# Context attention with one and with eight heads: turned scores computed directly, sums by a product with ones

## What was changed

The second block is written anew. A unit is now two batches (one head) or four heads of one batch (eight heads). Scores are still formed with queries on the partitions, but only for their maxima, which VectorE writes as columns of MC; TensorE turns MC and ScalarE copies it, negated, to MT. The scores are then formed a second time with the keys on the partitions, and a further product in the same accumulation (a broadcast column of the identity against MT) subtracts each query's maximum. One ScalarE instruction makes a unit's exponentials, which need no turning; products with V give the output with channels on the partitions, and products with ones give the sums, repeated over the partitions. VectorE takes the reciprocal of the sums and writes the product into AT. The copies Qc, Kc, the turns of probabilities and outputs and their copies are gone, and the loops over batches are unrolled. Of the lines removed only the buffers are shown.

```diff
+        if wide:
+            units = [[(0, 2 * u, [(slice(0, P), 0), (slice(0, P), 1)]), (2, 2 * u + 1, [(slice(0, P), 0), (slice(0, P), 1)])]
+                     for u in range(B // 2)]
+        else:
+            units = [[(2 * i + j, b, [(slice(hd * i, hd * (i + 1)), 2 * half + j)]) for j in range(2) for i in range(2)]
+                     for b in range(B) for half in range(2)]
+        NU = len(units)
+        PB = 1 if wide else 2
         with ExitStack() as part:
-            Qc = sb("Qc", [P, 2, G, SEQ], F32, part)
-            Kc = sb("Kc", [P, 2, G, KTOK], F32, part)
-            Pr = sb("Pr", [P, 2, NH, SC], F32, part)
-            PT = sb("PT", [P, 2, NH, NS, P], F32, part)
-            mx = sb("mx", [P, 2, NH, 2], F32, part)
-            nm = sb("nm", [P, 2, NH, 2], F32, part)
-            rs = sb("rs", [P, 2, 2, heads], F32, part)
-            rr = sb("rr", [P, 2, 2, heads], F32, part)
-            A = sb("A", [P, 2, DV], F32, part)
...
+            MC = sb("MC", [P, 2, 2, P], F32, part)
+            MT = sb("MT", [P, 2, SEQ], F32, part)
+            PT = sb("PT", [P, 2, 2, PB * SEQ], F32, part)
+            DN = sb("DN", [P, 2 * SEQ], F32, part)
+            ones = sb("ones", [P, P], F32, part)
...
+                    nc.gpsimd.memset(ones[:, :], 1.0).then_inc(s["mt_copied"].sem, 1)
...
+                    def scores(u):
+                        if u:
+                            pe.wait_ge(s["mx_done"].sem, s["mx_done"].at(u))
                         for qt in range(2):
+                            for r, b, parts in units[u]:
+                                q0 = b * SEQ + qt * P
+                                col = (r % 2 * 2 + qt) * CTX
+                                for k, (rows, g) in enumerate(parts):
+                                    mm = nc.tensor.matmul(ps[:, r // 2, col:col + CTX], Q[rows, g, q0:q0 + P], K[rows, g, key_cols(b)],
+                                                          start=(k == 0), stop=(k == len(parts) - 1), skip_group_check=True)
+                        mm.then_inc(s["sc_done"].sem, 1)
+                    def maxima(u):
+                        pe.wait_ge(s["mx_done"].sem, s["mx_done"].at(u + 1))
+                        if u:
+                            pe.wait_ge(s["mt_copied"].sem, s["mt_copied"].at(u + 1))
+                        for qt in range(2):
+                            mm = nc.tensor.transpose(ps[:, 7, qt * P:(qt + 1) * P], MC[:, u % 2, qt, :], c.ident)
+                        mm.then_inc(s["mt_done"].sem, 1)
+                    def turned_scores(u):
+                        if u:
+                            pe.wait_ge(s["ex_done"].sem, s["ex_done"].at(u))
+                        pe.wait_ge(s["mt_copied"].sem, s["mt_copied"].at(u + 2))
+                        for j in range(PB):
+                            heads_j = [x for x in units[u] if x[0] % 2 == j]
+                            for k in range(len(heads_j[0][2])):
+                                for r, b, parts in heads_j:
+                                    rows, g = parts[k]
+                                    nc.tensor.matmul(ps[0:CTX, 2 + r // 2, j * SEQ:(j + 1) * SEQ], K[rows, g, key_cols(b)],
+                                                     Q[rows, g, b * SEQ:(b + 1) * SEQ], start=(k == 0), stop=False, skip_group_check=True)
+                            for r, b, parts in heads_j:
+                                mm = nc.tensor.matmul(ps[0:CTX, 2 + r // 2, j * SEQ:(j + 1) * SEQ], 
+                                                      c.ident[half_rows(r), 64 * (r // 2) + j:64 * (r // 2) + j + 1].broadcast_to([64, CTX]),
+                                                      MT[half_rows(r), u % 2, :], start=False, stop=True, skip_group_check=True)
+                        mm.then_inc(s["st_done"].sem, 1)
+                    def values(u):
+                        pe.wait_ge(s["ex_done"].sem, s["ex_done"].at(u + 1))
+                        if u:
+                            pe.wait_ge(s["at_done"].sem, s["at_done"].at(u))
+                        for r, b, parts in units[u]:
+                            i, j = r // 2, r % 2
+                            probs = PT[0:CTX, u % 2, i, j * SEQ:(j + 1) * SEQ]
+                            if wide:
+                                for o in range(DH):
+                                    nc.tensor.matmul(ps[:, 4 + o, i * SEQ:(i + 1) * SEQ], V[0:CTX, b, o * P:(o + 1) * P], probs,
+                                                     start=True, stop=True, skip_group_check=True)
+                            else:
+                                h = 2 * parts[0][1] + i
+                                nc.tensor.matmul(ps[hd * i:hd * (i + 1), 4, j * SEQ:(j + 1) * SEQ], V[0:CTX, b, h * hd:(h + 1) * hd],
+                                                 probs, start=True, stop=True, skip_group_check=True)
+                        for r, b, parts in units[u]:
+                            i, j = r // 2, r % 2
+                            probs = PT[0:CTX, u % 2, i, j * SEQ:(j + 1) * SEQ]
+                            if wide:
+                                mm = nc.tensor.matmul(ps[:, 6, i * SEQ:(i + 1) * SEQ], ones[0:CTX, :], probs,
+                                                      start=True, stop=True, skip_group_check=True)
+                            else:
+                                mm = nc.tensor.matmul(ps[hd * i:hd * (i + 1), 6, j * SEQ:(j + 1) * SEQ], ones[0:CTX, 0:hd],
+                                                      probs, start=True, stop=True, skip_group_check=True)
+                        mm.then_inc(s["av_done"].sem, 1)
+                    pe.wait_ge(s["mt_copied"].sem, s["mt_copied"].at(1))
+                    scores(0)
+                    maxima(0)
+                    scores(1)
+                    for u in range(NU):
+                        turned_scores(u)
+                        if u + 1 < NU:
+                            maxima(u + 1)
+                        if u + 2 < NU:
+                            scores(u + 2)
+                        if u:
+                            values(u - 1)
+                    values(NU - 1)
...
+                    def copy_maxima(u):
+                        act.wait_ge(s["mt_done"].sem, s["mt_done"].at(u + 1))
+                        if u >= 2:
+                            act.wait_ge(s["st_done"].sem, s["st_done"].at(u - 1))
+                        nc.scalar.activation(MT[:, u % 2, :], ps[:, 7, 0:SEQ], ACT.Copy, scale=-1.0).then_inc(s["mt_copied"].sem, 1)
+                    act.wait_ge(s["mt_copied"].sem, s["mt_copied"].at(1))
+                    copy_maxima(0)
+                    for u in range(NU):
+                        act.wait_ge(s["st_done"].sem, s["st_done"].at(u + 1))
+                        if u >= 2:
+                            act.wait_ge(s["av_done"].sem, s["av_done"].at(u - 1))
+                        nc.scalar.activation(PT[0:CTX, u % 2, :, :], ps[0:CTX, 2:4, 0:PB * SEQ], ACT.Exp, scale=scale)\
+                            .then_inc(s["ex_done"].sem, 1)
+                        if u + 1 < NU:
+                            copy_maxima(u + 1)
...
+                    link = Chain(dve, s["dve_chain"])
+                    link(nc.vector.memset(MC[:, :, :, :], 0.0))
+                    def largest(u):
+                        dve.wait_ge(s["sc_done"].sem, s["sc_done"].at(u + 1))
+                        if u >= 2:
+                            dve.wait_ge(s["mt_done"].sem, s["mt_done"].at(u - 1))
+                        own = MC[:, u % 2, :, :].rearrange("p q (i j) -> p i j q", i=2)[:, :, 0:PB, :]
+                        nc.vector.tensor_reduce(own, ps[:, 0:2, 0:PB * 2 * CTX].rearrange("p i (j q n) -> p i j q n", j=PB, n=CTX),
+                                                AX.X, ALU.max).then_inc(s["mx_done"].sem, 1)
+                    def divide(u):
+                        dve.wait_ge(s["av_done"].sem, s["av_done"].at(u + 1))
+                        link(nc.vector.reciprocal(DN[:, :], ps[:, 6, :]))
+                        r, b, parts = units[u][0]
+                        if wide:
+                            out = AT[:, :, b * SEQ:(b + 2) * SEQ]
+                            total = DN[:, :].unsqueeze(1).broadcast_to([P, DH, 2 * SEQ])
+                            nc.vector.tensor_tensor(out, ps[:, 4:6, :], total, ALU.mult).then_inc(s["at_done"].sem, 1)
                         else:
+                            g = parts[0][1]
+                            out = AT[:, g:g + 2, b * SEQ:(b + 1) * SEQ]
+                            nc.vector.tensor_tensor(out, ps[:, 4, :].rearrange("p (g q) -> p g q", g=2),
+                                                    DN[:, :].rearrange("p (g q) -> p g q", g=2), ALU.mult).then_inc(s["at_done"].sem, 1)
+                    for u in range(NU + 1):
+                        if u < NU:
+                            largest(u)
+                        if u >= 2:
```

(117 more changed lines are left out.)

## The program it belongs to

```python
def _L0_xattn_ref(image_features, text_features, Wq, bq, Wk, bk, Wv, bv):   # one head, 256 wide
    query = jnp.einsum('bqi,ih->bqh', image_features, Wq) + bq
    key = jnp.einsum('bkt,th->bkh', text_features, Wk) + bk
    value = jnp.einsum('bkt,th->bkh', text_features, Wv) + bv
    scores = jnp.einsum('bqh,bkh->bqk', query, key) * scale
    weights = jax.nn.softmax(scores, axis=-1)
    return jnp.einsum('bqk,bkh->bqh', weights, value)

def _L3_xattn_ref(x, context, Wq, Wk, Wv, Wo, bo):                          # eight heads of 64
    ...
    scores = jnp.einsum('bhid,bhjd->bhij', q, k) * scale
    attn = jax.nn.softmax(scores, axis=-1)
    out = jnp.einsum('bhij,bhjd->bhid', attn, v)
    out = out.transpose(0, 2, 1, 3).reshape(B, Sq, h * d)
    return out @ Wo + bo
```

## The kernel as it stood

| | us |
|---|---|
| median of 3 runs | 3707.92 (3701.3 to 3738.38) |
| profiled execution | 3716.71, span 3714.5 |
| PE busy | 2545.9 (69%) |
| DVE busy | 1784.1 (48%) |
| ACT busy | 970.0 (26%) |
| POOL busy | 900.3 (24%) |
| second block, one head | 272.9 to 308.1 |
| second block, eight heads | 3229.9 to 3393.4 |

### Profiler output for the unedited kernel

One profiled execution on the slowest core, in us unless ns is written; L12 is line 12 of the kernel. 1 busy time (PEld: TensorE's weight loads), 2 busy tenths in 40 slices (PEclk: granted clock), 3 DMA queues, 4 the chain that ended last, 5 costly groups with the idle time before them and its releaser, 6 DMA issues. The chain is left out here.

```text
span 3714.5 us, 39849 instructions
## 1 busy us (share of the span) xinstructions
PE 2545.9 (69%) x13803; PEld 1640.9 (44%) x13803; DVE 1784.1 (48%) x4647; ACT 970.0 (26%) x1991; POOL 900.3 (24%) x859
## 2 busy tenths in 40 slices
PE   6776499787766357167735647777777755888665
PEld 4534388354343146024412235556655543475222
DVE  4534000474465212338474754554645364233887
ACT  0223022103313112020412323333333332242323
POOL 1100100400000510610000036666666500000342
PEclk9997699799988678589965878788878787857767
DMA  6300254320211255340010052111112100000000
GB/s 153 111 8 20 102 194 146 78 52 17 52 35 28 75 163 170 91 91 3 22 57 0 0 135 51 47 50 47 49 46 56 35 23 0 23 0 0 0 0 23
DMA packets 116663, 209.29 MB, mean 56 GB/s; under 512 B 38439, under 2 KB 67879, under 8 KB 112912
## 3 DMA queue, kind: packets, MB, share of 16 engines
q1 hardware_dynamic: 63344, 102.69, 10.3%
q0 software_dynamic: 53152, 104.45, 9.7%
HBM read 240.40 MB, written 49.09 MB: 78 GB/s over the span
## 5 line engine op out<-in xcount | busy, mean ns | idle before, releaser
L2668 POOL DMA_INDIRECT L2f_G<-in_L2f_table,L2f_idx x512 | 523.5, 1023 | 329.3 <-issue 146.2
L2725 PE MATMUL psum<-L2f_G,L2f_diag 128*128 128x256 f32 x1024 | 315.1, 461 | 184.0 <-issue 114.5
L2725 PEld LDWEIGHTS psum<-L2f_G,L2f_diag 128*128 128x128 f32 x1024 | 231.9, 232 | 262.9 <-issue 147.3
L2903 DVE CUSTOM_DVE_ANT_0 L2f_junk<-L2f_G,L2f_X 128x256 bf16<-128x256 f32 x512 | 186.2, 420 | 29.5 <-issue 18.9
L2795 ACT ACTIVATE L2f_diag<-const,L2f_actd 128x128 f32<-128x128 f32 x528 | 161.2, 388 | 50.9 <-issue 30.2
L1624 PE MATMUL psum<-L3f_h,weights 128*128 128x512 f32 x128 | 102.3, 952 | 72.4 <-DVE L3f_h L1673 72.4
L989 PE MATMUL psum<-constb 128*128 128x256 bf16 x512 | 81.8, 285 | 96.1 <-ACT L1a_PT L1152 24.7
L2702 PE MATMUL psum<-xT,L2f_mw 128*128 128x256 f32 x512 | 126.2, 391 | 0.5 <-issue 0.5
L2358 POOL DMA_INDIRECT slots_x<-L1f_rows,L1f_put x64 | 61.6, 963 | 245.7 <-ACT L1f_rows L2400 226.5
L2922 DVE TENSOR_TENSOR L2f_acc<-psum,xT 128x256 f32<-128x256 f32 x16 | 6.8, 425 | 226.5 <-PE psum L2732 132.6
L1468 PE MATMUL psum<-L0f_xeT,L0f_we 128*128 128x256 f32 x480 | 107.8, 383 | 0.9 <-DVE L0f_xeT L1503 0.9
(11 more groups left out here) (668 smaller groups left out, 5514.2 us busy)
## 6 DMA issues: line engine op xcount, KB each, us to landing
L1f_we<-in_L1f_w SPq DMA_DIRECT2D x32, 384.0 KB, 3.6
slots_x<-zeros POOLq DMA_DIRECT2D x16, 512.0 KB, 11.7
L1f_xe<-slots_x SPq DMA_DIRECT2D x32, 256.0 KB, 3.8
slots_y<-L1f_ye SPq DMA_DIRECT2D x32, 256.0 KB, 2.3
L2f_G<-in_L2f_table,L2f_idx POOLq DMA_INDIRECT x512
L2x_wb<-in_L2x_w SPq DMA_DIRECT2D x1, 4096.0 KB, 12.1
L0f_xe<-slots_x SPq DMA_DIRECT2D x15, 256.0 KB, 8.7
slots_y<-L0f_ye SPq DMA_DIRECT2D x15, 256.0 KB, 9.1
```

What stands on the lines that cost most here:

```text
L2668: nc.gpsimd.indirect_dma_start(out=G[:, h, k, :], out_offset=None, in_=ins["L2f_table"], in_offset=bass.IndirectOffsetOnAxis(ap=IDX[:, t, ...
L2725: mm = nc.tensor.matmul(ps[:, MIX_BANK + t % 2, 0:D], diag[:, i % 2, k, :], row[:, D:2 * D], start=(h == 0 and k == 0), stop=(h == HEADS - ...
L2903: e = V.tensor_tensor_reduce(out=junk[:, k, :], in0=row[:, 0:D], in1=X[:, t % 3, :], scale=1.0, scalar=0.0, op0=ALU.mult, op1=ALU.add, acc ...
```

## Expected

TensorE was taken to bound the eight-head window, at a granted clock of 0.53, before the change; afterwards a loop through VectorE's division. One head +14 and eight heads +10 gave +24 on 3707.9, rounded to 3730 us, between 3698 and 3762.

## Timing with the edit

Run time stayed within half a per cent, up by 0.41%.

| | us |
|---|---|
| before, median of 42 runs | 3712.87 |
| after, median of 42 runs | 3729.93 |
| ratio, with its 95% interval | 1.0041 [1.0027, 1.0055] |

The change makes the kernel slower by 0.41%, about 15 us. (The ratios here are the timing record's own, not the quotients of the medians beside them; the two differ by up to 0.0016.) I bound the two blocks in both traces by the same marks: from the start of VectorE's last copy of V to the first instruction of the next block that reads AT. These are the windows of the one-head block, of the eight-head block and of a stretch inside the latter, first before (the blocks of the earlier trace rows, with the wider marks), then after. The columns are us, busy time of PE, PEld, DVE, ACT and POOL, the granted clock, DMA share, GB/s.

A forecast was written before the change was run, and what follows sets the result against it.

The forecast's parts named there:

- likeliest case: Whole kernel: time within 1% of before, chance 0.60, against 0.07 for faster and 0.33 for slower by over 1%.
- The reciprocal's price: VectorE, both blocks: 6.25 ns an element from 203 ns for 8 and 253 ns for 16, so 3.35 us for 512.
- The loop: Eight heads, a unit: 4.2 + 1.2 + 0.7 of waits + 0.5 + 1.6 + 1.8 = 10.0 us, about 12 at lower clock.
- the turned scores: TensorE, new blocks: the scores formed with keys on the partitions fit beside the division; no size given.
- One head: One-head window, 4 units: 4.7 + 0.7 + 0.8 + 2.1 + 2.7 = 11 us, with the ends 49 us, +14.
- the ends: Both windows' ends, which overlap less or lack terms; included in 49 us for one head, 160 to 197 for eight.
- Eight heads: Eight-head window, 16 units of 10.0 us at full clock, about 12 at lower: 160 to 197 us, estimated 174, +10.
- the waits: Eight-head unit: 0.7 us of waits within the 10.0 us sum.
- the scores: Eight-head unit on TensorE: 1.6 us; tiled instructions expected to run in pairs, though sixteen of four heads take 1.14 us.
- since TensorE idles more: Eight-head window: reason for an estimate nearer the full-clock end of 160 to 197 us, 174; granted clock before 0.53.
- The strongest way to slower: Eight-head window: clock stays at its lower level, window takes 197 us; with one head's +14 the kernel takes 3755 us.

## Review

### Why the prediction was right, and where its sizes were off

The prediction was 3730 us, 22 above the time before; the measured kernel is 15 us slower (ratio 1.0041 [1.0027, 1.0055]), which is within 1%, as its likeliest case said.

**The main cause** of the 15 us is the reciprocal of the sums in the one-head block. The new blocks compute it for 512 elements per partition and unit, since the sums come out of the product with ones repeated over the partitions; before it was 16 elements a batch (2 with one head). It takes 3.36 us and lies on a loop with TensorE, whose values wait for the division and, with eight heads, through VectorE's queue, whose scores do too. With a copy in its place (the division left out) the one-head block took 37.3 us instead of 51.4, and the eight-head block 102.5 instead of 165.1. Before the change they took 36.1 and 164.9. So with the copy the one head would be 1.2 us off the block before and the eight heads 62 us below it; with the reciprocal the one head loses 15 us and the eight heads lose their whole gain. With the one-head stage alone put back the kernel was level with before (0.9983 [0.9960, 1.0007]). With eight heads its place in the queue counts beside its length: with the reciprocal kept and the maxima taken one unit earlier in VectorE's queue, ahead of the division, that block took 117.2 us and the kernel was faster than before (0.9899 [0.9880, 0.9918]); the one-head block stayed at 50.9.

**The reciprocal's price.** From 203 ns for 8 elements and 253 ns for 16 I took 6.25 ns an element and 3.35 us; it measured 3.357. The extrapolation over a factor of 32 held. The Trainium skill ("VectorE: DVE Perf Modes", First, the fixed hardware budget) says that VectorE runs a reciprocal as an iterative divide with a repeat count of 8. The trace fits that in kind: it takes 3357 ns against 691 for the product over as many elements, 4.9 times as long and not eight.

**The loop.** A round is one unit: four heads of one batch, or two batches of the one head. I had for it values, division by the sums, the next unit's maxima in the same VectorE queue, the turn of these maxima on TensorE, scores, and values again. With eight heads the trace shows it link by link, with TensorE idle 3.33 us in each round. Taking one link out, by putting the maxima ahead of the division, brought the eight-head block from 165.1 to 117.2 us. That the turned scores hide beside the division held.

**One head.** Forecast +14, from 35.2 to 49; measured +15.2, by marks that lie a little wider (36.1 to 51.4). The division was priced right, 4.7 us against 4.6, but that the sum came so near is partly luck. It had four rounds of 11 us, each with maxima and scores (2.8 us), and 5 us for the ends. The trace has three rounds of 10.0, 7.6 and 9.7 us (the reciprocals start at 294.30, 304.30, 311.93 and 321.63) and 24 us outside them, 19.1 ahead of the first. All scores for maxima were done before the first division, and a single round waits for maxima. In place of these terms stand values at the lower clock, 3.04 and 3.75 us in two of the three rounds against 1.9 undisturbed, and longer ends.

**Eight heads.** Here the sum was too high: forecast +10 (174 us), measured +0.2. It priced a unit at 10.0 us at the full clock and about 12 at the lower; both were too much. One round of the new block ran at nearly the full clock (0.98) and took 8.65 us:

```profile
3262.78 3.36 DVE L629 RECIPROCAL L3x_DN<-psum 128x512 f32<-128x512 f32 x1 [4.90 <-PE psum L576]
...
3268.35 1.16 PE L522 MATMUL psum<-L3x_K,L3x_Q 64*128 64x120 f32 x16
...
3271.43 3.36 DVE L629 RECIPROCAL L3x_DN<-psum 128x512 f32<-128x512 f32 x1 [3.50 <-PE psum L576]
```

The mis-sized terms are the waits, 0.7 us in the sum, of which the trace shows about 0.1, and the scores: I had 1.6 us, and the sixteen instructions took 1.16. In the one-head block sixteen that fill all rows took 1.94 us, so I read the difference as halves of the rows at work at once. In the steady stretch a round took 10.2 us at a clock of 0.84, where I had 12 for the lower level: the clock fell in a part of each round only. The ends went the other way. The fifteen rounds took 144.05 us and the rest of the block 21.05, where the sum had 16 units at full clock with nothing added, 160 us, as its lower bound.

**The clock.** I expected a clock nearer the full one "since TensorE idles more". It did rise, 0.53 to 0.84, so the direction came out right, but the reason is not borne out. With the maxima taken ahead of the division TensorE is busy for 51 of 60 us instead of 40, and the clock is 1.00. Within the new block idle time lowers it. Four pieces of one round of the kernel after follow, as us, busy time of PE, PEld, DVE, ACT and POOL, the granted clock, DMA share and GB/s: the wait, the turn of the maxima behind it, the scores, and the end of the round; the values lie between the last two.

```profile
3334.60:3337.90 3.30, 0.00 (x0) 0.00 (x0) 3.24 (x3) 1.02 (x1) 0.00 (x0) 1.00 0.00 0
3337.93:3338.29 0.36, 0.36 (x2) 0.20 (x2) 0.00 (x0) 0.00 (x0) 0.00 (x0) 0.97 0.00 0
3338.29:3340.29 2.00, 2.00 (x18) 1.79 (x17) 0.00 (x0) 0.38 (x1) 0.00 (x0) 0.50 0.00 0
3341.60:3344.80 3.20, 3.20 (x28) 2.01 (x24) 1.84 (x1) 0.00 (x0) 0.00 (x0) 0.99 0.00 0
```

The turn still runs at 0.97; the scores behind it are at 0.50 and take 2.06 us, where an undisturbed unit takes 1.16. The Trainium skill ("TensorE: Matmul & The Clock Gate", HAM oscillation — how this bites in real kernels) describes bursts parted by waits that each start at the throttled clock. The trace agrees that a slow stretch follows the wait, but the clock falls behind the start of the burst and not ahead of it. Why the clock of the new block is higher than that of the one before stays open.

So the reciprocal costs twice. A round takes 10.24 us with it and 5.98 with the copy in its place (at a clock of 1.00): 2.67 of the 4.26 us between them are the reciprocal's own, and 1.59 are the slow matmuls, as much as lies between 10.24 and the 8.65 us of the round at 0.98. Over the block that is 43 and 20 of the 62.6 us.

**The strongest way to slower**, the lower clock throughout the eight-head block and 3755 us, did not happen: over that block the clock was 0.84, and its lower level came up in a part of each round only.

### What to carry to other kernels

A layout that saves turns can spread one small row of sums over many columns and all partitions; count the reciprocal by elements per partition, for here its 6.25 ns an element, with the waits and the slow matmuls that it brought, ate a gain of 62 us. Where two engines feed each other, walk the circle of waits, and look at what stands behind a long instruction in a queue: moving the work that the other engine needs next ahead of it was worth 48 us without changing one instruction. And price a wait of TensorE with the slower matmuls behind it, not by its own length alone.

### What the runs showed of the hardware that I had not expected

The granted clock does not follow TensorE's busy share. In 60 us of the eight-head block it was 0.50 before the change at 52.2 us busy (moving sides of 64, 120 and 128 columns, weight loads busy for 44.9 us, turns of probabilities and outputs among the products), 0.84 after it at 40.0 us busy, and 1.00 with the maxima ahead of the division at 51.1 us busy. The Trainium skill ("TensorE: Matmul & The Clock Gate", What's actually happening) says that activity releases the throttle; the last two agree, the block of before does not, if activity is read as the profile's busy time. What in the old mix of instructions held the clock at its lower level, 1.2 GHz, was not tried.

After a wait of 4.80 us in the one-head block eight instructions of values took 3.75 us at a granted clock of 0.50, and after one of 2.45 us 1.97 us at 1.00. The length of the wait doesn't settle it alone: in the eight-head block the first two waits, of 3.33 and 3.09 us, were followed by scores of 1.16 us, and the ten after them, of 3.33 as well, by scores of 2.06. In the kernel after:

```profile
309.06 1.97 PE L563 MATMUL psum<-L0x_PT,L0x_V 120*128 120x256 f32 x8 [2.45 <-DVE L0x_AT L634]
...
316.69 3.75 PE L563 MATMUL psum<-L0x_PT,L0x_V 120*128 120x256 f32 x8 [4.80 <-DVE L0x_AT L634]
```
